# Eviction order on VectorE, roots and sums on ScalarE, and gates on GpSimd in a one-core decoder layer

## The chip, the cores and the metric

The kernel runs on one core of a Trainium2 chip. The metric is the time of one execution on the device, in microseconds. TensorE is PE in the rows, VectorE is DVE, ScalarE is ACT and GpSimd is POOL. All data of the part that matters is float32.

## What is computed

A decoder layer on x (4 x 512 tokens of width 512): attention to a memory of 512 rows with 8 heads of 128, iterated three times, then a product with a context through FP8 rounding, then a feed-forward block with block-shared exponents. The change lies in the attention:

```
Q = layernorm(hidden) @ Wq.T ;  K, V from layernorm(memory)
for _ in range(3):
    scores = einsum('bhsd,hnd->bhsn', xi, K) * beta
    w = entmax15(scores)              # square(clip(x - tau, 0)), sum over n is 1
    xi = einsum('bhsn,hnd->bhsd', w, V)
out = xi @ Wo.T
```

The reference finds tau by sorting. The kernel finds it by four improving steps: it clips the scores at a threshold, takes the sum and the sum of squares of what is left, and moves the threshold.

## The kernel before

`prepare` transposes weights and makes K, V and Q; `attend` holds the attention; `finish` holds the rest. In `attend` the 2048 tokens are worked in four quarters of 512. A quarter, a step and a head are one **chain** (96 chains), and a chain has four tiles of 128 tokens x 512 memory rows. The chains run through a pipeline of **slots**, one chain entering at each slot `g`, and each engine has a written program for a slot, in which the chains of ages 0 to 6 are served:

- age 0: TensorE makes four score tiles (L746, two PSUM banks); VectorE evicts each to `X` with its row maximum (L1026, `take_scores`), then sets the start threshold from the maxima (L1041, `start_tau`).
- ages 1 and 2 (the early steps): GpSimd clamps the tiles at the threshold into a ring of six buffers `pooled` (L650, `raise_to`); VectorE takes statistics of each (L1035, `take_pooled`), and a dozen small steps on 128x8 or 128x16 numbers (`early_program`) give the next thresholds. ScalarE gives the root and the fourth root (L824, L826).
- age 3: ScalarE clips and sums the tiles (L810), and squares and sums them (L813).
- age 4: ScalarE clips into `clipped` (L803), VectorE takes statistics (L1031). Ages 3 and 4 share the late steps (`late_program`: halves, denominator L998, numerator, reciprocal, division, move L1016), with a root on ScalarE (L820, `late_root`).
- age 5: GpSimd adds the threshold (L667) and clamps below zero (L671), giving the roots of the weights in `X`.
- age 6: TensorE transposes (L689, in two groups of eight), ScalarE squares into `wT` (L833), TensorE multiplies with the values (L757), ScalarE evacuates to `xi` or `xf` (L878) in the next slot.

In 48 of the slots 9 to 95 further work comes to TensorE: a query projection (L773, in blocks of eight slots, copied by ScalarE in L839) and an output projection (L787, halves in blocks of eight slots, added by VectorE in L1050 in every second one).

The order on VectorE in a slot is written out in `slot`: three evictions (`FIRST_SCORES`), the eight statistics of ages 1 and 2, then the fourth eviction, the start threshold, and four statistics of age 4. Between these main items the small steps are dealt out by tuples: `TAIL_AFTER` (the last six early steps, of the slot before), `LATE_AFTER` (the ten late steps) and `EARLY_AFTER` (the first six early steps). Entry i tells how many follow item i. Semaphores tie the engines, and an engine does its instructions strictly in the written order. GpSimd waits by way of a **gate**: `wait_for` waits for one semaphore and issues a 128x4 addition (L642), so that the passes behind it need no wait of their own. There are six gates a slot, among them two ahead of each group of four clamps: one for the threshold (`tau_started` or `early_steps`) and one for the ring (`pooled_used`). `run_slots` writes 15 slots, then a loop of three passes of 24 slots, then the rest.

Of the kernel before, what the change touches and what calls it, by code (L numbers as in the profile page):

```python
# [13 lines left out]
P = 128  # L14
# [17 lines left out]
QT = 4  # L32
# [24 lines left out]
POOL_RING = 6  # L57
# [8 lines left out]
EARLY_HEAD = 6  # L66
EARLY_AFTER = (2, 1, 1, 1, 1)
TAIL_AFTER = (2, 1, 1, 2)
LATE_AFTER = (1, 1, 1, 2, 0, 2, 1, 1, 1)
QPROJ = 18  # L70
# [444 lines left out]
def attend(nc, io, res):  # L515

    kT, v, wqT, woT, xi = res["kT"], res["v"], res["wqT"], res["woT"], res["xi"]
    with ExitStack() as ctx:
        def sb(name, shape, dt=F32):
            return ctx.enter_context(nc.sbuf_tensor(name, shape, dt))  # L520
# [18 lines left out]
        ntau = sb("a_ntau", [P, 2, 3, QT])  # L539
        gate, ones = sb("a_gate", [P, 6, QT]), sb("a_ones", [P, QT])  # L540
        early_sums, late_sums = sb("a_early_sums", [P, W, 2]), sb("a_late_sums", [P, 2, W, 2])
# [88 lines left out]
        def _(pool):  # L630
# [7 lines left out]

            def wait_for(kind, semaphore, count):

                pool.wait_ge(semaphore, count)
                pool.tensor_tensor(gate[:, kind, :], ones[:, :], ones[:, :], ALU.add)  # L642

            def raise_to(g, trip, j, n):


                if n + QT > POOL_RING:
                    wait_for(j - 1, pooled_used, before("pool", g, trip, n - before("pool", g) + QT - POOL_RING))
                for t in range(QT):
                    pool.tensor_scalar(pooled[:, (n + t) % POOL_RING, :], X[:, (g - j) % H, t, :], HUGE,  # L650
                                       tau[:, g % 2, j - 1, t:t + 1], ALU.min, ALU.max).then_inc(pooled_done, 1)

            def slot(g, trip):
                n = before("pool", g)
                if active(g, 1):
                    wait_for(2, tau_started, before("start", g, trip))
                    raise_to(g, trip, 1, n)
                    n += QT
                if active(g, 2):
                    wait_for(3, early_steps, early(g - 1, trip))  # L660
                    raise_to(g, trip, 2, n)
                if not active(g, WEIGHTS):
                    return
                c = (g - WEIGHTS) % H
                wait_for(4, late_steps, late(g - 1, trip))
                for t in range(QT):
                    pool.tensor_scalar(X[:, c, t, :], X[:, c, t, :], ntau[:, g % 2, 2, t:t + 1], 1.0,  # L667
                                       ALU.add, ALU.mult).then_inc(weights_added, 1)
                wait_for(5, weights_added, before("weights", g, trip, QT))
                for t in range(QT):  # L670
# [126 lines left out]
        def _(act):  # L797
# [7 lines left out]

            def sum_tile(g, trip, t):

                if before("sum", g) + t:
                    act.wait_ge(sum_steps, sums_made(g, trip, 2 * t))
                nc.scalar.activation(summed[:, :], X[:, (g - 3) % H, t, :], ACT.Relu, bias=ntau[:, g % 2, 0, t:t + 1],  # L810
                                     accum_out=late_sums[:, g % 2, t, 0:1]).then_inc(sum_steps, 1)
                act.wait_ge(sum_steps, sums_made(g, trip, 2 * t + 1))
                nc.scalar.activation(summed[:, :], summed[:, :], ACT.Square,  # L813
                                     accum_out=late_sums[:, g % 2, t, 1:2]).then_inc(sum_steps, 1)
# [7 lines left out]
            def early_root(g, trip):  # L822
                act.wait_ge(early_steps, early(g, trip, EARLY_ROOT))
                nc.scalar.activation(root[:, :], early_sums[:, :, 1], ACT.Sqrt).then_inc(rooted, 1)  # L824
                act.wait_ge(rooted, early_roots(g, trip, 1))
                nc.scalar.activation(quart[:, :], root[:, :], ACT.Sqrt).then_inc(rooted, 1)  # L826
# [14 lines left out]
            def slot(g, trip):  # L841
# [7 lines left out]
                if g >= H:  # L849
                    take_query(g - 1, trip)  # L850
                if active(g, VALUES):
                    square(g, trip, 1)
                if EVENTS["late"](g - 1):
                    late_root(g - 1, trip)
                if active(g, 3):
                    act.wait_ge(early_steps, early(g - 1, trip))
                    for t in range(0, 2):
                        sum_tile(g, trip, t)
                if active(g, 4):
# [3 lines left out]
                if active(g, 3):  # L863
                    sum_tile(g, trip, 2)
                if EVENTS["early"](g):
                    early_root(g, trip)
                if active(g, 3):
                    sum_tile(g, trip, 3)

# [15 lines left out]
        def _(vec):  # L885
# [175 lines left out]
            def slot(g, trip):  # L1061
# [3 lines left out]
                tiles = [(j, t) for j in EARLY if active(g, j) for t in range(QT)]  # L1065
                main += [lambda k=k, jt=jt: take_pooled(g, trip, *jt, k) for k, jt in enumerate(tiles)]
                if not active(g, 0):
# [8 lines left out]
                head = early_program(g, trip)[:EARLY_HEAD] if EVENTS["early"](g) else []  # L1076
                main = [lambda t=t: take_scores(g, trip, t) for t in range(FIRST_SCORES, QT) if active(g, 0)]
                if active(g, 0):
                    main.append(lambda: start_tau(g, trip))
                main += [lambda t=t: take_clipped(g, trip, t) for t in range(QT) if active(g, 4)]  # L1080
                k = o_half(g)
# [628 lines left out]
```

## Time and profile before

| | |
|---|---|
| time, median of 3 runs | 1826.53 us (1824.37 to 1830.91) |
| the profiled execution | 1828.49 us, span 1826.6 us, mean granted clock 0.896 |
| attention slots 9 to 95 | 206.71 to 1324.57 us, 1117.86 us |
| busy in the span | PE 79%, DVE 87%, ACT 71%, POOL 63% |

A row of the costliest groups or of a timeline names the line, the engine and the operation, then output <- input with shapes. In a timeline the first number is the start, the second the duration from the first to the last of the merged instructions, and the brackets hold the idle time of the engine before it and the instruction that ended it. Durations of neighbours overlap a little, so the distance between two starts tells what an instruction costs an engine. A slot is taken from one start of L1041 to the next; in windows the columns are the stretch, its length, and each engine's busy time in it.

### The profile page before, as it was taken

Reading aid. Unit: us, or ns where it says so; the run is one execution under the profiler, and the core shown is the slowest. Engines: PE = TensorE matmul, PEld = TensorE weight load, DVE = VectorE, ACT = ScalarE, POOL = GpSimd, SP = SyncE. Lnnn points to the kernel's source line nnn. Section 1 sums busy time; section 2 is a strip of 40 time slices with the busy share of each in tenths; the row PEclk is TensorE's granted clock in tenths of the full one; section 3 lists DMA queues with packets and bytes.
Section 4 is the critical chain, followed back from the end, with each engine's and each line's share of the span. In section 5 each row is a group of like instructions: output and inputs, shape, how many; then the busy total and the mean of one; then the engine's idle time right before and its main releaser. Section 6 shows DMA issues by size and latency. Waiting matters only on the chain. (4 is left out here: it accounts for less than half of the span.)

```text
span 1826.6 us, 25884 instructions
## 1 busy us (share of the span) xinstructions
PE 1438.8 (79%) x4964; PEld 695.0 (38%) x4984; DVE 1593.8 (87%) x4695; ACT 1298.8 (71%) x2809; POOL 1150.2 (63%) x2147
## 2 busy tenths in 40 slices
PE   6776888998899799889989979998769032218998
PEld 3522433454344344344445534443334011103443
DVE  5667888999999899999989999998955988999887
ACT  2226788999889899888889988888884042345665
POOL 0036788999899899889889998989862320020000
PEclk9888899999999999999989999999979556558999
DMA  7200000000000100000100000010021202000000
GB/s 242 115 0 25 22 1 1 1 1 24 1 1 2 48 1 1 24 1 1 49 1 2 1 1 1 1 47 1 1 93 69 92 1 101 26 0 0 29 28 36
DMA packets 20966, 49.99 MB, mean 27 GB/s; under 512 B 3776, under 2 KB 6336, under 8 KB 18368
## 3 DMA queue, kind: packets, MB, share of 16 engines
q1 hardware_dynamic: 16576, 45.62, 6.7%
q10 hardware_dynamic: 4224, 2.66, 0.5%
q14 instruction: 123, 1.01, 0.2%
q8 instruction: 43, 0.70, 0.2%
HBM read 36.72 MB, written 11.53 MB: 26 GB/s over the span
## 5 line engine op out<-in xcount | busy, mean ns | idle before, releaser
L650 POOL TENSOR_SCALAR a_pooled<-X,a_tau 128x512 f32<-128x512 f32 x768 | 518.4, 692 | 0.0
L1035 DVE BATCH_NORM_STATS2 a_state<-a_pooled 128x6 f32<-128x512 f32 x768 | 503.7, 686 | 1.5 <-POOL a_pooled L650 1.5
L746 PE MATMUL a_score_ps<-kT,xi 128*128 128x512 f32 x768 | 419.3, 663 | 78.3 <-DVE X L1026 43.1
L757 PE MATMUL a_value_ps<-a_wT,v 128*128 128x512 f32 x768 | 350.4, 599 | 0.0
L1026 DVE TENSOR_SCALAR_CACHE_REDUCE X<-a_score_ps 128x512 f32<-128x512 f32 x384 | 260.2, 678 | 99.9 <-PE a_score_ps L746 96.6
L689 PE MATMUL a_turn_ps<-a_ident,X 128*128 128x128 f32 x1536 | 254.1, 293 | 85.1 <-POOL X L671 59.4
L833 ACT ACTIVATE a_wT<-a_turn_ps 128x1024 f32<-128x1024 f32 x192 | 195.3, 1017 | 158.7 <-PE a_turn_ps L689 152.7
L810 ACT ACTIVATE a_summed<-X,a_ntau 128x512 f32<-128x512 f32 x384 | 273.4, 712 | 10.3 <-DVE a_ntau L955 7.1
L689 PEld LDWEIGHTS a_turn_ps<-a_ident,X 128*128 128x128 f32 x1536 | 182.0, 148 | 249.6 <-issue 142.5
L1031 DVE BATCH_NORM_STATS2 a_state<-a_clipped 128x6 f32<-128x512 f32 x384 | 257.9, 676 | 8.1 <-ACT a_clipped L803 8.1
L667 POOL TENSOR_SCALAR X<-X,a_ntau 128x512 f32<-128x512 f32 x384 | 259.5, 693 | 8.5
L813 ACT ACTIVATE a_summed<-a_summed 128x512 f32<-128x512 f32 x384 | 241.9, 630 | 12.1
L746 PEld LDWEIGHTS a_score_ps<-kT,xi 128*128 128x128 f32 x768 | 148.4, 211 | 263.1 <-DVE X L1026 117.2
L803 ACT ACTIVATE a_clipped<-X,a_ntau 128x512 f32<-128x512 f32 x384 | 244.3, 706 | 1.1 <-DVE a_ntau L1016 0.9
L671 POOL TENSOR_SCALAR X<-X 128x512 f32<-128x512 f32 x384 | 225.9, 616 | 7.0
L642 POOL TENSOR_TENSOR a_gate<-a_ones 128x4 f32<-128x4 f32 x575 | 110.3, 201 | 188.8 <-DVE a_ntau L955 67.0
L757 PEld LDWEIGHTS a_value_ps<-a_wT,v 128*128 128x128 f32 x768 | 140.9, 194 | 140.6 <-issue 118.6
L1581 PE MATMUL f_turn_ps<-f_ident,kT 128*128 128x128 bf16 x192 | 24.4, 298 | 112.4 <-DVE kT L1478 105.7
L773 PE MATMUL a_proj_ps<-a_zq,wqT 128*128 128x512 f32 x248 | 111.5, 592 | 0.0
L1432 POOL TENSOR_TENSOR raw<-raw,f_lnw 128x2048 f32<-128x2048 f32 x3 | 14.0, 4690 | 116.5 <-ACT raw L1374 116.5
L787 PE MATMUL a_proj_ps<-woT,a_xf 128*128 128x512 f32 x192 | 86.3, 592 | 0.0
L810 ACT ACTIVATION_READ_ACCUMULATOR a_summed<-X,a_ntau 128x1 f32 x384 | 72.1, 188 | 0.0
(198 smaller groups left out, 1852.9 us busy)
## 6 DMA issues: line engine op xcount, KB each, us to landing
raw<-in_L_ffn_W_dram SPq DMA_DIRECT2D x8, 1024.0 KB, 5.0
X<-in_x_dram SPq DMA_DIRECT2D x4, 1024.0 KB, 18.6
scratch_zT<-p_zT SPq DMA_DIRECT2D x4, 1024.0 KB, 4.4
a_zq<-scratch_zT SPq DMA_DIRECT2D x4, 1024.0 KB, 4.9
a_x<-in_x_dram SPq DMA_DIRECT2D x4, 1024.0 KB, 5.1
X<-in_ctx_dram SPq DMA_DIRECT2D x1, 4096.0 KB, 13.5
out_dram<-f_result SPq DMA_DIRECT2D x16, 256.0 KB, 2.0
scratch_x<-a_x SPq DMA_DIRECT2D x3, 1024.0 KB, 4.6
```

The costliest lines, as they stand in the source:

```text
L650: pool.tensor_scalar(pooled[:, (n + t) % POOL_RING, :], X[:, (g - j) % H, t, :], HUGE, tau[:, g % 2, j - 1, t:t + 1], ALU.min, ALU.max).th ...
L667: pool.tensor_scalar(X[:, c, t, :], X[:, c, t, :], ntau[:, g % 2, 2, t:t + 1], 1.0, ALU.add, ALU.mult).then_inc(weights_added, 1)
L671: pool.tensor_scalar(X[:, c, t, :], X[:, c, t, :], HUGE, 0.0, ALU.min, ALU.max)\
L689: last = pe.transpose(turn_ps[:, n % 2, t * P:(t + 1) * P], X[:, c, t, n * P:(n + 1) * P], ident[:, :])
L746: pe.matmul(score_ps[:, t % 2, :], xi[:, c, t * P:(t + 1) * P], kT[:, c, :], start=True, stop=True).then_inc(scores_done, 1)
L757: last = pe.matmul(value_ps[:, 0, :], v[:, n, c * HD:(c + 1) * HD], wT[:, n, :], start=n == 0, stop=n == NC - 1)
L803: nc.scalar.activation(clipped[:, n % RING, :], X[:, (g - 4) % H, t, :], ACT.Relu, bias=ntau[:, g % 2, 1, t:t + 1]).then_inc(clip_done, 1)
L810: nc.scalar.activation(summed[:, :], X[:, (g - 3) % H, t, :], ACT.Relu, bias=ntau[:, g % 2, 0, t:t + 1], accum_out=late_sums[:, g % 2, t, ...
L813: nc.scalar.activation(summed[:, :], summed[:, :], ACT.Square, accum_out=late_sums[:, g % 2, t, 1:2]).then_inc(sum_steps, 1)
L1026: vec.tensor_scalar(X[:, g % H, t, :], score_ps[:, t % 2, :], 1.0, None, ALU.mult, ALU.max, accum_out=zmax[:, t:t + 1]).then_inc(scores_ta ...
L1031: vec.bn_stats(late_stats[:, t, :], clipped[:, (before("clip", g) + t) % RING, :]).then_inc(clip_used, 1)
L1035: vec.bn_stats(early_stats[:, (j - 1) * QT + t, :], pooled[:, (before("pool", g) + k) % POOL_RING, :])\
```

## The change

VectorE: of the statistics of ages 1 and 2, two now stand ahead of the third eviction; the start threshold comes after the first statistic of age 4 and not ahead of it; the tuples are changed to match. ScalarE: the late root comes ahead of the second square of weights, the first sum pass of tile 0 also, the root and the fourth root of the early steps each stand between passes of tiles 2 and 3. GpSimd: one gate with both waits ahead of each group of clamps, four gates a slot for six.

```diff
-EARLY_AFTER = (2, 1, 1, 1, 1)
+EARLY_AFTER = (1, 1, 1, 1, 1, 1)
 TAIL_AFTER = (2, 1, 1, 2)
-LATE_AFTER = (1, 1, 1, 2, 0, 2, 1, 1, 1)
+LATE_AFTER = (1, 1, 1, 2, 2, 1, 1, 1)
...
-            def wait_for(kind, semaphore, count):
+            def wait_for(kind, *counts):
-                pool.wait_ge(semaphore, count)
+                for semaphore, count in counts:
+                    pool.wait_ge(semaphore, count)
                 pool.tensor_tensor(gate[:, kind, :], ones[:, :], ones[:, :], ALU.add)
-            def raise_to(g, trip, j, n):
+            def raise_to(g, trip, j, n, semaphore, count):
+                counts = [(semaphore, count)]
                 if n + QT > POOL_RING:
-                    wait_for(j - 1, pooled_used, before("pool", g, trip, n - before("pool", g) + QT - POOL_RING))
+                    counts.append((pooled_used, before("pool", g, trip, n - before("pool", g) + QT - POOL_RING)))
+                wait_for(j - 1, *counts)
...
                 if active(g, 1):
-                    wait_for(2, tau_started, before("start", g, trip))
-                    raise_to(g, trip, 1, n)
+                    raise_to(g, trip, 1, n, tau_started, before("start", g, trip))
                     n += QT
                 if active(g, 2):
-                    wait_for(3, early_steps, early(g - 1, trip))
-                    raise_to(g, trip, 2, n)
+                    raise_to(g, trip, 2, n, early_steps, early(g - 1, trip))
...
-                if active(g, VALUES):
-                    square(g, trip, 1)
                 if EVENTS["late"](g - 1):
                     late_root(g - 1, trip)
                 if active(g, 3):
-                    act.wait_ge(early_steps, early(g - 1, trip))
-                    for t in range(0, 2):
-                        sum_tile(g, trip, t)
+                    sum_first(g, trip, 0)
+                if active(g, VALUES):
+                    square(g, trip, 1)
+                if active(g, 3):
+                    sum_second(g, trip, 0)
+                    sum_first(g, trip, 1)
+                    sum_second(g, trip, 1)
                 if active(g, 4):
                     act.wait_ge(late_steps, late(g - 1, trip))
                     for t in range(QT):
                         clip(g, trip, t)
                 if active(g, 3):
-                    sum_tile(g, trip, 2)
+                    sum_first(g, trip, 2)
                 if EVENTS["early"](g):
                     early_root(g, trip)
                 if active(g, 3):
-                    sum_tile(g, trip, 3)
+                    sum_second(g, trip, 2)
+                if EVENTS["early"](g):
+                    early_quart(g, trip)
+                if active(g, 3):
+                    sum_first(g, trip, 3)
+                    sum_second(g, trip, 3)
...
-                main += [lambda k=k, jt=jt: take_pooled(g, trip, *jt, k) for k, jt in enumerate(tiles)]
+                stats = [lambda k=k, jt=jt: take_pooled(g, trip, *jt, k) for k, jt in enumerate(tiles)]
+                main = main[:2] + stats[:2] + main[2:] + stats[2:]
...
+                main += [lambda t=t: take_clipped(g, trip, t) for t in range(QT) if active(g, 4)]
                 if active(g, 0):
-                    main.append(lambda: start_tau(g, trip))
-                main += [lambda t=t: take_clipped(g, trip, t) for t in range(QT) if active(g, 4)]
+                    main.insert(2, lambda: start_tau(g, trip))
```

`sum_first` is the first pass of `sum_tile` (L810) and `sum_second` its second (L813); `early_root` and `early_quart` are the two halves of the former `early_root` (L824, L826). `sum_first` of tile 0 waits for `early_steps` itself.

## Rows read from the trace of the kernel before

**Rows 1.** Busy times and shares of the span, from the page.

```profile
PE 1438.8 (79%) x4964; PEld 695.0 (38%) x4984; DVE 1593.8 (87%) x4695; ACT 1298.8 (71%) x2809; POOL 1150.2 (63%) x2147
```

**Rows 2.** Windows: slots 9 to 95, the first and last projection block, a loop edge.

```profile
206.71:1324.57 1117.86, 1011.12 (x3166) 486.92 (x3166) 1039.77 (x3755) 979.38 (x2287) 1000.93 (x1915) 0.96 0.02 9
325.79:424.41 98.62, 96.61 (x315) 48.41 (x316) 94.59 (x346) 92.18 (x217) 91.86 (x177) 1.00 0.00 1
...
1104.06:1205.68 101.62, 99.55 (x315) 48.99 (x316) 97.14 (x348) 88.89 (x210) 92.05 (x177) 0.98 0.00 1
590.33:604.79 14.46, 11.59 (x39) 5.54 (x38) 12.55 (x45) 11.21 (x28) 11.53 (x23) 1.00 0.38 150
```

**Rows 3.** Windows of single slots: query, plain, output with VectorE's pass, low clock.

```profile
692.77:705.10 12.33, 12.27 (x41) 6.19 (x40) 11.83 (x44) 11.58 (x29) 11.49 (x23) 1.00 0.00 1
742.12:754.45 12.33, 9.73 (x33) 4.47 (x34) 11.82 (x45) 11.09 (x28) 11.48 (x23) 1.00 0.00 1
820.96:833.97 13.01, 12.81 (x41) 6.14 (x40) 12.74 (x46) 11.11 (x28) 11.60 (x23) 1.00 0.00 0
...
768.47:782.43 13.96, 11.42 (x33) 5.00 (x34) 11.83 (x44) 11.09 (x28) 11.52 (x23) 0.88 0.01 2
```

**Rows 4.** Timeline of POOL in a query slot.

```profile
708.91 0.35 POOL L642 TENSOR_TENSOR a_gate<-a_ones 128x4 f32<-128x4 f32 x2
709.25 2.71 POOL L650 TENSOR_SCALAR a_pooled<-X,a_tau 128x512 f32<-128x512 f32 x4
...
712.76 0.20 POOL L642 TENSOR_TENSOR a_gate<-a_ones 128x4 f32<-128x4 f32 x1 [0.56 <-DVE a_state L1035]
...
721.25 0.36 POOL L642 TENSOR_TENSOR a_gate<-a_ones 128x4 f32<-128x4 f32 x2
```

**Rows 5.** Timeline of DVE in the same slot.

```profile
710.34 0.69 DVE L1026 TENSOR_SCALAR_CACHE_REDUCE X<-a_score_ps 128x512 f32<-128x512 f32 x1 [0.47 <-PE a_score_ps L746]
...
711.10 0.70 DVE L1035 BATCH_NORM_STATS2 a_state<-a_pooled 128x6 f32<-128x512 f32 x1
...
711.99 1.29 DVE L1035 BATCH_NORM_STATS2 a_state<-a_pooled 128x6 f32<-128x512 f32 x2
```

**Rows 6.** Timeline of PE in the same slot.

```profile
708.12 1.32 PE L689 MATMUL a_turn_ps<-a_ident,X 128*128 128x128 f32 x8
709.28 1.88 PE L746 MATMUL a_score_ps<-kT,xi 128*128 128x512 f32 x4
711.00 1.04 PE L689 MATMUL a_turn_ps<-a_ident,X 128*128 128x128 f32 x8
```

**Rows 7.** Timeline of ACT: two sum tiles, and the second square.

```profile
700.76 0.71 ACT L810 ACTIVATE a_summed<-X,a_ntau 128x512 f32<-128x512 f32 x1
...
701.59 0.63 ACT L813 ACTIVATE a_summed<-a_summed 128x512 f32<-128x512 f32 x1
...
702.35 0.72 ACT L810 ACTIVATE a_summed<-X,a_ntau 128x512 f32<-128x512 f32 x1
...
712.07 1.02 ACT L833 ACTIVATE a_wT<-a_turn_ps 128x1024 f32<-128x1024 f32 x1 [0.56 <-PE a_turn_ps L689]
```

**Rows 8.** Timelines: the start threshold beside POOL at rest, and at work.

```profile
102.00 0.16 DVE L1041 TENSOR_SCALAR a_tau<-a_zmax 128x4 f32<-128x4 f32 x1
...
102.25 0.35 POOL L642 TENSOR_TENSOR a_gate<-a_ones 128x4 f32<-128x4 f32 x2 [7.36 <-DVE a_tau L1041]
...
705.10 0.50 DVE L1041 TENSOR_SCALAR a_tau<-a_zmax 128x4 f32<-128x4 f32 x1
...
705.55 0.69 POOL L667 TENSOR_SCALAR X<-X,a_ntau 128x512 f32<-128x512 f32 x1
```

**Rows 9.** Timelines of the engines in a slot with low clock.

```profile
772.59 3.58 PE L746 MATMUL a_score_ps<-kT,xi 128*128 128x512 f32 x4
...
774.54 0.69 DVE L1026 TENSOR_SCALAR_CACHE_REDUCE X<-a_score_ps 128x512 f32<-128x512 f32 x1 [1.37 <-PE a_score_ps L746]
...
777.07 1.02 ACT L833 ACTIVATE a_wT<-a_turn_ps 128x1024 f32<-128x1024 f32 x1 [2.68 <-PE a_turn_ps L689]
```

More of the change, by code:

```diff
@@ L539, in attend @@
         ntau = sb("a_ntau", [P, 2, 3, QT])
-        gate, ones = sb("a_gate", [P, 6, QT]), sb("a_ones", [P, QT])
+        gate, ones = sb("a_gate", [P, 4, QT]), sb("a_ones", [P, QT])
         early_sums, late_sums = sb("a_early_sums", [P, W, 2]), sb("a_late_sums", [P, 2, W, 2])
@@ L664, in slot @@
                 c = (g - WEIGHTS) % H
-                wait_for(4, late_steps, late(g - 1, trip))
+                wait_for(2, (late_steps, late(g - 1, trip)))
                 for t in range(QT):
@@ L668, in slot @@
                                        ALU.add, ALU.mult).then_inc(weights_added, 1)
-                wait_for(5, weights_added, before("weights", g, trip, QT))
+                wait_for(3, (weights_added, before("weights", g, trip, QT)))
                 for t in range(QT):
@@ L804, in clip, with sum_first, sum_second @@
                                      bias=ntau[:, g % 2, 1, t:t + 1]).then_inc(clip_done, 1)
-            def sum_tile(g, trip, t):
+            def sum_first(g, trip, t):
                 if before("sum", g) + t:
                     act.wait_ge(sum_steps, sums_made(g, trip, 2 * t))
+                if t == 0:
+                    act.wait_ge(early_steps, early(g - 1, trip))
                 nc.scalar.activation(summed[:, :], X[:, (g - 3) % H, t, :], ACT.Relu, bias=ntau[:, g % 2, 0, t:t + 1],
                                      accum_out=late_sums[:, g % 2, t, 0:1]).then_inc(sum_steps, 1)
+            def sum_second(g, trip, t):
                 act.wait_ge(sum_steps, sums_made(g, trip, 2 * t + 1))
@@ L824, in early_root, with early_quart @@
                 nc.scalar.activation(root[:, :], early_sums[:, :, 1], ACT.Sqrt).then_inc(rooted, 1)
+            def early_quart(g, trip):
                 act.wait_ge(rooted, early_roots(g, trip, 1))
```

## The prediction

> **What bounds the kernel now.** I read the busy shares first [rows 1]: VectorE leads with 87%, but no engine is full, so shares alone decide nothing. The windows come next: from slot 9 on, 87 head slots take 1117.86 us of the 1826.6 us span [rows 2]; everything the diff touches lies there and in the few slots before and after. Single slots [rows 3] show four kinds. A plain slot takes 12.33 us. A slot with a projection on TensorE takes 12.33 too, with TensorE busy for 12.27. In the output-projection blocks every second slot has one more VectorE pass and takes 13.01. And 21 slots without a projection (768.47 to 782.43 is one), in which the mean granted clock is 0.87 or 0.88, take 13.38 to 14.04 (288.8 us together).
>
> Then the timelines of one 12.33 us slot, to find the loop that closes. GpSimd stands once, 0.56 us, for VectorE's statistics [rows 4]. VectorE stands once, 0.47 us, at the third eviction, for TensorE's third score tile [rows 5]. TensorE can start that tile only behind the first eight transposes, whose last ones want GpSimd's last pass over the weights, over at about 708.93 [rows 4, 6]. So the loop is: weights done (708.93), transposes, third score (starts 709.28), third eviction (710.34), two statistics (711.10 and 711.99, the second over at 712.6), GpSimd let go (712.76), then 2.69 of clamps, a gate, 2.7, a gate, 2.3: weights done at 721.25, 12.32 us later. This sum is the slot, so this loop and no engine sets it.
>
> **VectorE's order.** The first two statistics go ahead of the third eviction. The loop above then has no TensorE in it: statistics 0 and 1 need only GpSimd's tiles 0 and 1, which come about 0.67 and 1.35 after the clamps start [rows 4]. Counting from GpSimd's weights done, T (708.93 in these rows), with 0.61 for a statistic, 0.60 for an eviction and 0.07 to 0.1 for a small step [rows 5]: the merged gate ends at T+0.17, tile 1 is there at T+1.5, statistic 1 ends at T+2.2, the last small steps of the thresholds at T+2.4. GpSimd's own four clamps last until T+2.9, so its 0.56 goes whole, with about 0.4 to spare. The eviction that now stands behind the statistics starts at T+2.5, and its score tile is done by about T+1.3 at full clock, so its 0.47 is gone as well. The score bank is freed 1.3 us later, but TensorE wants that bank only for the next head's tile 0, after the values: free.
>
> **GpSimd's gates.** Two gates ahead of the clamps last 0.35 [rows 4], one alone 0.20 before the next starts at 0.17: each of two merged pairs saves 0.17. GpSimd's slot becomes 12.33 - 0.56 - 0.34 = 11.43 us.
>
> **VectorE's threshold step.** Without its idle time VectorE's slot is 12.33 - 0.47 = 11.86 us. The start threshold (L1041) lasts 0.16 where GpSimd stands, and 0.50 where it works: there it ends at 705.60, and GpSimd's pass that began at 705.55 had just followed another [rows 8]. So 0.34 of the 11.86 is a wait for a pass of GpSimd, and 11.86 - 0.34 = 11.52 is what VectorE needs at least. Moved behind a statistic it lands, by my layout, at T+8.6, in the last of GpSimd's four passes that add the threshold (6.05 to 8.75). Bounds: nothing (in a gate) to about 0.6 (just behind a pass's start); I take 0.23, the fourth pass being near its end. VectorE's slot: 11.75, bounds 11.52 to 12.12. The Trainium skill (SBUF — State Buffer, Who interferes with whom) says that a plain tensor_scalar in a two-port mode and a GpSimd instruction exclude each other for the whole instruction; by it the move saves nothing of itself, only a change of phase does. The rows agree with it.
>
> The later places of the other steps are free: find_step, second and third thresholds keep statistics 0 and 1 as their neighbours; the weights' own move ends one statistic earlier in count, at T+5.4, and GpSimd asks for it at T+5.8. Early sums (the input of the early roots) come behind the third clipped statistic and no longer the second, 0.6 later.
>
> **ScalarE.** Late root and first sum pass now fill the time in which it waited 0.56 for the second transposes [rows 7], and each pass set between a sum and its square hides a semaphore's way: a sum and its square start 0.83 apart where the engine needs 0.62, a square and the next sum 0.76 [rows 7]. Three or four such gaps of 0.14 to 0.21 go, some 0.5 us. From 12.33 - 0.56 = 11.77 with a query copy it falls to about 11.3, without one to 10.8. Against that stand two waits: the late root wants sums that end at about T+2.5 (ScalarE could be there at T+2.0), and the early root wants sums that end at about T+10.1 (there at T+9.5). **Queued behind** the late root are sum 0 and the second square, and through it TensorE's last values; behind the early root are square 2, sum 3 and the next slot's first square, evacuation and query copy. The two waits, 0.5 and 0.6, are one: if ScalarE comes 0.6 later at the first it has no wait left there, and 10.8 + 0.6 = 11.4 is still under 11.75. So I cost them at nothing; unabsorbed, the slot is 10.8 + 1.1 = 11.9 and with the query copy 12.1 to 12.4.
>
> **TensorE.** Four matmuls of 512 columns take 1.72 (709.28 to 711.00), so 0.43 each [rows 6]; a projection slot has 24 of them, 10.3, with two groups of transposes. The second group takes about 0.87 (1.04 less the overlap of some 0.17 that the 1.88 of the scores shows against 1.72), the first 1.16 (708.12 to 709.28) since it waits for GpSimd. So 0.29 is waiting: 12.33 - 0.29 = 12.04 is the floor there, and such a slot can win 0.3 at most. In output blocks VectorE's pair is 2 x 11.75 + 0.7 = 24.2, so 12.1; I take 12.1 for all 48.
>
> **Slots with a low clock.** In one of them [rows 9] the third and fourth scores take 3.58 instead of 1.88, the third eviction stands 1.37, and ScalarE 2.68 for the transposes. Changed: the slow third tile ends at about T+2.1, before VectorE asks (T+2.5): nothing. The transposes end at T+4.8, ScalarE asks at T+3.4: 1.4 late, of which its slack (clips are wanted at T+7.9, there at T+7.1 otherwise) takes half. I keep 0.7 a slot; bounds 0 and today's 1.4 (13.75 mean against 12.33).
>
> **The sum.** Projection slots: 601.65 now (six blocks of eight; 98.62 first, 101.62 last [rows 2]), 48 x 12.1 = 580.8 after: -20.9. The three slots at the loop's edge (42.61 together, 14.46 the first [rows 2]) gain a plain slot's 0.6 each: -1.8. The other 36 (1117.86 - 601.65 - 42.61 = 473.6): 36 x 11.75 + 21 x 0.7 = 437.7: -35.9. Filling and draining wait on query copies behind ScalarE's slot and on its transposes; it is 0.5 shorter and the early root 0.6 later: -2, from -5 to +3. Together -60.6. The profiled execution took 1828.49 (span 1826.6), so 1768; the median of the three runs is 1826.53, so **1766**.
>
> **The rivals.**
> 1. ScalarE's two root waits add up instead of merging. Other slots 12.1: 36 x 12.1 + 14.7 = 450.3, -23.3 in place of -35.9: 1779; with low-clock slots at today's 1.4 as well: 1793. For it: both roots ask for sums that VectorE gives later in its order than today. Against: the slack above. Chance 0.12.
> 2. The threshold step meets a fresh pass of GpSimd every slot. VectorE's slot is 11.52 + 0.6 = 12.12, and no projection slot is under that: 36 x 12.12 + 14.7 = 451.0, -22.6 in place of -35.9: 1780. Chance 0.08. This is the shared-port rule of the Trainium skill's page above at its dearest.
> 3. The clock no longer falls, since TensorE's idle part of a slot shrinks from 2.6 (9.73 busy of 12.33 [rows 3]) to 2.0: 14.7 less, 1751. Chance 0.10. The Trainium skill (TensorE: Matmul & The Clock Gate, What's actually happening) says that activity is what releases the throttle; the projection slots, at 1.00, agree.
> 4. The stall only moves: VectorE now stands at statistics 0 and 1 for GpSimd's tiles, as long as it stood for the score tile. For it: VectorE would ask 0.1 before tile 0. Against: 0.47 is more than that. 1826. Chance 0.07.
> 5. Slower. The denominator of the late thresholds is queued behind the third eviction; with the clock at half during scores that tile is slow. If the clock falls in every slot without a projection (21 of 36 now), and the tile lands 1 us or more after statistic 1 has ended, each takes today's dearest 14.0: 39 x 14.0 = 546 against 516.2, +30, less 20.9: 1836. It decides when TensorE's transposes, not GpSimd, lag by that 1 us. Chance 0.08.
>
> **How the numbers follow.** Forecast 0.55 (its own range 1750 to 1785). Faster is the forecast with rivals 1 to 3: 0.85; a difference under 0.3%, about what a measurement of this kernel can tell, is rival 4: 0.07; slower 0.08. The low end adds 11.52 slots to rival 3, part of the way: 1745; the high end takes 12.12 slots, today's 1.4 in low-clock slots and 12.3 projection slots: 36 x 12.12 + 29.7 = 466.0 and 48 x 12.3 = 590.4, so -18.9 and 1807. Left out: rivals 4 and 5.
>
> **What would show it.** GpSimd without a wait for L1035; VectorE at the third eviction without a wait for L746 even at half clock; L1041 at 0.2 to 0.5; plain slots of 11.6 to 11.9, projection slots of 12.0 to 12.2 with TensorE busy throughout; ScalarE's wait for L689 near zero outside low-clock slots. The forecast is wrong if plain slots stay over 12.1, if ScalarE stands at both roots, or if more slots than 21 show a clock below 0.9.

## The result, and the profile after

The changed kernel takes 1755.64 us (median of 4 runs, 1750.08 to 1757.23) against 1826.31 us; the ratio is 0.9604, 95% interval 0.9576 to 0.9632. The forecast was 1766. The profiled execution took 1750.08 us with a span of 1748.2 us; it is the quickest of its four, so the sums below, made between the two profiled executions (-78.4 us), are 8 us larger than the medians' difference.

Busy times and shares from the page after, to set beside [rows 1]:

```profile
PE 1402.7 (80%) x4964; PEld 671.5 (38%) x4984; DVE 1582.2 (91%) x4695; ACT 1282.7 (73%) x2809; POOL 1113.4 (64%) x1956
```

191 instructions of GpSimd, its merged gates, are gone from the count. The windows of slots 9 to 95, of a plain slot and of a slot with a query projection, for [rows 2, 3] (the line numbers of the new kernel are some 1 to 15 higher):

```profile
743.45:755.27 11.82, 10.17 (x34) 4.34 (x32) 11.82 (x45) 10.91 (x28) 11.11 (x20) 1.00 0.00 0
635.36:647.86 12.50, 12.50 (x43) 6.33 (x42) 11.98 (x46) 11.72 (x29) 10.97 (x20) 1.00 0.01 2
202.26:1249.17 1046.91, 977.76 (x3166) 464.79 (x3164) 1031.63 (x3755) 964.85 (x2288) 967.58 (x1740) 1.00 0.03 9
```

In a plain slot VectorE is busy from end to end: 11.82 of 11.82. Before, no engine was. And the granted clock of TensorE is 1.00 in every one of the 87 slots; before, 24 had a lower one, 21 of them among the 36 other slots and three in the blocks of eight. Projection slots are uneven (11.83, 12.50, 11.99), but their blocks of eight are even (96.2 to 96.7 us).

The waits between 250 and 1230 us:

```profile
POOL a_gate L643 <- DVE a_ntau L969: 51.6, 81, 2.8
...
ACT a_root L829 <- DVE a_early_sums L942: 25.9, 76, 0.4
...
ACT a_root_l L825 <- DVE a_late_sums L1001: 21.2, 44, 0.9
```

GpSimd, which stood 0.56 for a statistic, now stands about as long (51.6 us in 81 waits) for the third threshold, which VectorE gives: it waits for the engine that is the bound. ScalarE stands at both roots, 0.3 to 0.5 each time, and has room for it (busy 10.91 in the plain slot above).

Now VectorE's timeline in a plain slot, from the first eviction to the third, and GpSimd's beside it:

```profile
733.90 0.67 DVE L1040 TENSOR_SCALAR_CACHE_REDUCE X<-a_score_ps 128x512 f32<-128x512 f32 x1
734.50 0.08 DVE L1040 DVE_READ_ACCUMULATOR X<-a_score_ps 128x1 f32 x1
734.50 0.15 DVE L951 SCALAR_TENSOR_TENSOR a_fall<-a_root,a_state 128x8 f32<-128x8 f32 x1
734.57 0.61 DVE L954 TENSOR_TENSOR a_state<-a_root,a_quart 128x8 f32<-128x8 f32 x1
735.10 0.15 DVE L989 COPY a_late_means<-a_state 128x8 f32<-128x8 f32 x1
...
735.86 0.15 DVE L993 TENSOR_TENSOR a_late_squares<-a_state,a_late_means 128x8 f32<-128x8 f32 x1
...
737.55 0.68 DVE L1040 TENSOR_SCALAR_CACHE_REDUCE X<-a_score_ps 128x512 f32<-128x512 f32 x1
738.16 0.08 DVE L1040 DVE_READ_ACCUMULATOR X<-a_score_ps 128x1 f32 x1
738.16 0.15 DVE L1012 SCALAR_TENSOR_TENSOR a_den<-a_root_l,a_late_sums 128x8 f32<-128x8 f32 x1
...
743.45 0.15 DVE L1055 TENSOR_SCALAR a_tau<-a_zmax 128x4 f32<-128x4 f32 x1
```

```profile
734.47 2.70 POOL L653 TENSOR_SCALAR a_pooled<-X,a_tau 128x512 f32<-128x512 f32 x4
...
740.76 2.69 POOL L668 TENSOR_SCALAR X<-X,a_ntau 128x512 f32<-128x512 f32 x4
743.53 0.20 POOL L643 TENSOR_TENSOR a_gate<-a_ones 128x4 f32<-128x4 f32 x1
```

The third eviction and the denominator stand for nothing. The start threshold (L1055) lasts 0.15 and not 0.50: it begins as GpSimd's last addition ends (740.76 and 2.69). But the root minus the fourth root (L954) lasts 0.61, and the next step starts 0.53 later where 0.08 is usual. It ends at 735.18, and GpSimd's first clamp, which began at 734.47 and takes a quarter of the 2.70, ends at about the same time. In a plain slot of the kernel before the same step took 0.16:

```profile
745.90 0.16 DVE L940 TENSOR_TENSOR a_state<-a_root,a_quart 128x8 f32<-128x8 f32 x1
```

By the distance to the next start, which tells what a step costs, VectorE lost 0.29 at the start threshold in the slot of [rows 8] (0.40 where 0.11 is usual; 0.24 in the mean of the plain slots at full clock) and loses 0.45 at the roots now.

By stretches, between the two profiled executions, in us:

| | before | after | measured | forecast |
|---|---|---|---|---|
| 48 slots with a projection | 601.65 | 577.47 | -24.2 | -20.9 |
| 3 slots at the loop's edge | 42.61 | 43.26 | +0.7 | -1.8 |
| 36 other slots | 473.60 | 426.18 | -47.4 | -35.9 |
| all else (filling 4.5, from slot 96 on 3.0) | | | -7.5 | -2 |
| together | | | -78.4 | -60.6 |

The clock has a large part in this. At 12.33 us each the 36 other slots would have taken 443.9 before, so 29.7 of their 47.4 us are slots with a low clock that are gone, and 17.7 are the shorter slot. Why the slots at the loop's edge gained nothing stays open.

### The profile page after: what moved, and what is told of

Read it like the earlier page. It is cut to its first block and busy times, and to the rows that moved or that the text cites. A ratio compares the mean times of both kernels' runs of the same rounds, so it can differ in the third digit from the quotient of the medians.

```text
span 1748.2 us, 25668 instructions
## 1 busy us (share of the span) xinstructions
PE 1402.7 (80%) x4964; PEld 671.5 (38%) x4984; DVE 1582.2 (91%) x4695; ACT 1282.7 (73%) x2809; POOL 1113.4 (64%) x1956
## 5 line engine op out<-in xcount | busy, mean ns | idle before, releaser
L747 PE MATMUL a_score_ps<-kT,xi 128*128 128x512 f32 x768 | 400.0, 629 | 58.3 <-ACT xi L846 26.9
L758 PE MATMUL a_value_ps<-a_wT,v 128*128 128x512 f32 x768 | 354.7, 604 | 0.0
L690 PE MATMUL a_turn_ps<-a_ident,X 128*128 128x128 f32 x1536 | 233.9, 283 | 62.5 <-POOL X L672 30.5
L813 ACT ACTIVATE a_summed<-X,a_ntau 128x512 f32<-128x512 f32 x384 | 274.6, 715 | 8.9 <-DVE a_ntau L969 5.7
L1045 DVE BATCH_NORM_STATS2 a_state<-a_clipped 128x6 f32<-128x512 f32 x384 | 262.9, 692 | 12.2 <-ACT a_clipped L804 12.2
L690 PEld LDWEIGHTS a_turn_ps<-a_ident,X 128*128 128x128 f32 x1536 | 176.8, 143 | 206.8 <-issue 92.9
L747 PEld LDWEIGHTS a_score_ps<-kT,xi 128*128 128x128 f32 x768 | 134.6, 195 | 241.5 <-DVE X L1040 117.5
L758 PEld LDWEIGHTS a_value_ps<-a_wT,v 128*128 128x128 f32 x768 | 135.8, 192 | 150.0 <-issue 99.8
L643 POOL TENSOR_TENSOR a_gate<-a_ones 128x4 f32<-128x4 f32 x384 | 76.0, 198 | 145.4 <-DVE a_ntau L969 88.1
L818 ACT ACTIVATION_READ_ACCUMULATOR a_summed<-a_summed 128x1 f32 x384 | 72.1, 188 | 0.0
```

The costliest lines, as they stand in the source:

```text
L690: last = pe.transpose(turn_ps[:, n % 2, t * P:(t + 1) * P], X[:, c, t, n * P:(n + 1) * P], ident[:, :])
L747: pe.matmul(score_ps[:, t % 2, :], xi[:, c, t * P:(t + 1) * P], kT[:, c, :], start=True, stop=True).then_inc(scores_done, 1)
L758: last = pe.matmul(value_ps[:, 0, :], v[:, n, c * HD:(c + 1) * HD], wT[:, n, :], start=n == 0, stop=n == NC - 1)
L1045: vec.bn_stats(late_stats[:, t, :], clipped[:, (before("clip", g) + t) % RING, :]).then_inc(clip_used, 1)
```

## The experiments

Ratios are to the kernel before, of runs on the same chip, with 95% intervals. Slot times are distances between two starts of the start threshold in the trace, and the time given for plain slots is the usual one at full clock.

**VectorE's order alone.** From the kernel before:

```diff
-LATE_AFTER = (1, 1, 1, 2, 0, 2, 1, 1, 1)
+LATE_AFTER = (1, 1, 1, 2, 2, 1, 1, 1)
...
-                main += [lambda k=k, jt=jt: take_pooled(g, trip, *jt, k) for k, jt in enumerate(tiles)]
+                stats = [lambda k=k, jt=jt: take_pooled(g, trip, *jt, k) for k, jt in enumerate(tiles)]
+                main = main[:2] + stats[:2] + main[2:] + stats[2:]
```

> The kernel before with VectorE's order alone changed: statistics 0 and 1 ahead of the third eviction, late steps dealt out to match. Start threshold, ScalarE and GpSimd stay as before. Theory: the loop through TensorE is open, but the denominator now comes right behind the third eviction, about 3.1 us after the weights are done, while the late root still stands behind the second square, at about 4.1 us. VectorE then stands 0.9 us for the root each slot; plain slots 12.2 to 12.5 us, 1805 to 1830 us in all. Rival (the order on VectorE is the whole gain): plain slots of 11.9, 1755 to 1770.

Measured: 1873.45 us, ratio 1.0261 (1.0240 to 1.0281). Slower than any theory gave. Plain slots take 12.91. The waits from 250 to 1300 us, and the denominator's row in one slot:

```profile
POOL a_gate L642 <- DVE a_ntau L1016: 85.4, 79, 3.0
DVE a_den L998 <- ACT a_root_l L820: 85.3, 79, 3.0
```

```profile
709.89 0.17 DVE L998 SCALAR_TENSOR_TENSOR a_den<-a_root_l,a_late_sums 128x8 f32<-128x8 f32 x1 [0.84 <-ACT a_root_l L820]
```

The two waits are one loop: weights done, transposes, scores, transposes, second square, late root, denominator, move (L1016), GpSimd's weights. It runs through TensorE like the loop that was opened, and through the third and fourth scores as well. The wait at the root was expected and has the size expected (0.84); the slot was put 0.4 to 0.7 too short, since the move then comes to GpSimd a microsecond late (85.4 us in 79 slots), which had not been counted.

**All but VectorE's order.** The changed kernel with the same lines put back:

```diff
-LATE_AFTER = (1, 1, 1, 2, 2, 1, 1, 1)
+LATE_AFTER = (1, 1, 1, 2, 0, 2, 1, 1, 1)
...
-                stats = [lambda k=k, jt=jt: take_pooled(g, trip, *jt, k) for k, jt in enumerate(tiles)]
-                main = main[:2] + stats[:2] + main[2:] + stats[2:]
+                main += [lambda k=k, jt=jt: take_pooled(g, trip, *jt, k) for k, jt in enumerate(tiles)]
```

> The changed kernel with the third eviction put back ahead of the statistics. Theory: the loop weights done, transposes, third score, third eviction, two statistics, clamps, weights is closed again and sets 12.0 to 12.35 us a plain slot (the gate merged behind it saves at most 0.17); 1805 to 1825 us. Rival (the loop was not the bound, the start threshold and ScalarE were): under 1775.

Measured: 1824.14 us, ratio 0.9972 (0.9959 to 0.9985), plain slots 12.36, and 28 of the 87 slots with a low clock. The waits again show both halves of the old loop:

```profile
POOL a_gate L643 <- DVE a_state L1049: 112.7, 82, 3.2
...
DVE X L1040 <- PE a_score_ps L747: 68.6, 85, 2.1
```

So the loop through the third score is the bound when it is closed, whatever ScalarE and the gates do.

**ScalarE's order of before** in the changed kernel:

```diff
+                if active(g, VALUES):
+                    square(g, trip, 1)
                 if EVENTS["late"](g - 1):
                     late_root(g - 1, trip)
                 if active(g, 3):
-                    sum_first(g, trip, 0)
-                if active(g, VALUES):
-                    square(g, trip, 1)
-                if active(g, 3):
-                    sum_second(g, trip, 0)
-                    sum_first(g, trip, 1)
-                    sum_second(g, trip, 1)
+                    for t in range(0, 2):
+                        sum_first(g, trip, t)
+                        sum_second(g, trip, t)
...
                     sum_first(g, trip, 2)
+                    sum_second(g, trip, 2)
                 if EVENTS["early"](g):
                     early_root(g, trip)
-                if active(g, 3):
-                    sum_second(g, trip, 2)
-                if EVENTS["early"](g):
                     early_quart(g, trip)
```

> The changed kernel with ScalarE's order of before. Theory: VectorE stands for the late root behind the second square as in the first of these runs; plain slots 12.0 to 12.4, 1790 to 1820 us. Rival (ScalarE's order is off the path): plain slots stay at 11.83, 1756 us.

Measured: 1840.93 us, ratio 1.0073 (1.0055 to 1.0090), plain slots 12.78, longer than either theory gave, with the standing for the late root that was expected, here 0.84:

```profile
617.30 0.17 DVE L1008 SCALAR_TENSOR_TENSOR a_den<-a_root_l,a_late_sums 128x8 f32<-128x8 f32 x1 [0.84 <-ACT a_root_l L825]
```

So without ScalarE's order the other parts together make the kernel slower than it was.

**Two edits alone.** The kernel before with VectorE's order and this:

```diff
-                if active(g, VALUES):
-                    square(g, trip, 1)
                 if EVENTS["late"](g - 1):
                     late_root(g - 1, trip)
+                if active(g, VALUES):
+                    square(g, trip, 1)
```

> The kernel before with two edits alone: statistics 0 and 1 ahead of the third eviction on VectorE, and the late root ahead of the second square on ScalarE. Theory: each of the two moves opens one loop through TensorE and either alone leaves the other closed; together they give nearly the whole gain: plain slots are VectorE's 11.52 and one wait for GpSimd of 0 to 0.5, 11.6 to 12.0, 1750 to 1775 us. Rival (the split sum passes and the split roots carry a part of their own): plain slots over 12.1, 1785 us or more.

Measured: 1774.57 us, ratio 0.9716 (0.9692 to 0.9739), plain slots 12.07. One edit costs 2.6%, the two together gain 2.8%. The time is at the upper end of what was expected and the slot just over it, since one wait for GpSimd was counted and two came. VectorE is busy throughout a plain slot, and the two waits stand in the start threshold and at the roots:

```profile
453.05 0.41 DVE L940 TENSOR_TENSOR a_state<-a_root,a_quart 128x8 f32<-128x8 f32 x1
...
461.25 0.57 DVE L1041 TENSOR_SCALAR a_tau<-a_zmax 128x4 f32<-128x4 f32 x1
```

**The start threshold's operand at a stride of two words,** in the kernel before:

```diff
-        zmax = sb("a_zmax", [P, QT])
+        zmax = sb("a_zmax", [P, QT, 2])
```

> The kernel before with the row maxima at a stride of two words, so that the start threshold's operand is not contiguous. Theory: if contiguity is what lets that step collide with GpSimd, its 0.50 falls to 0.16; and since a loop through GpSimd and TensorE sets the slot, not VectorE, VectorE only stands 0.8 instead of 0.47 at the third eviction and the time stays at 1826 within 0.3%. Rival (VectorE's own length sets the slot): 0.34 a slot less, 1797 us.

Measured: 1830.19 us, ratio 1.0016 (1.0002 to 1.0031): no change worth the name. But this decides nothing on what VectorE's length is worth, since the wait did not go:

```profile
L1041 DVE TENSOR_SCALAR a_tau<-a_zmax 128x4 f32<-128x4 f32 x81 | 38.2, 471 | 0.0
```

The mean over the slots from about 250 us on is 471 ns with the stride and 472 without. That contiguity matters for this step is refuted.

**The start threshold at its old place** in the changed kernel:

```diff
-EARLY_AFTER = (1, 1, 1, 1, 1, 1)
+EARLY_AFTER = (2, 1, 1, 1, 1)
...
+                if active(g, 0):
+                    main.append(lambda: start_tau(g, trip))
                 main += [lambda t=t: take_clipped(g, trip, t) for t in range(QT) if active(g, 4)]
-                if active(g, 0):
-                    main.insert(2, lambda: start_tau(g, trip))
```

> The changed kernel with the start threshold back ahead of the first statistic of age 4 and its small steps dealt out as before. Theory: VectorE sets the plain slots, so its 0.14 of waiting between two small steps comes back, and a wait for GpSimd's pass of 0 to 0.5 by the phase: plain slots 11.97 to 12.3, 1762 to 1775 us; early sums come one statistic sooner, so ScalarE's wait for them (27 us in all now) goes, which is worth nothing. Rival (the two waits on GpSimd's port trade places and their sum stays): 1756.

Measured: 1752.57 us, ratio 0.9560 (0.9539 to 0.9581), plain slots 11.84: the rival was right. The start threshold waits again, the roots less:

```profile
440.55 0.51 DVE L1055 TENSOR_SCALAR a_tau<-a_zmax 128x4 f32<-128x4 f32 x1
444.34 0.26 DVE L954 TENSOR_TENSOR a_state<-a_root,a_quart 128x8 f32<-128x8 f32 x1
```

By itself this part of the change is worth nothing that these intervals can tell. But ten of the 87 slots show a low clock here, and none did in the changed kernel, although the plain slots are as long (11.84 and 11.83).

**The fourth root in PSUM:**

```diff
-        root_l = psum("a_root_l", 1)[:, 0, 0:W]
+        roots = psum("a_root_l", 1)
+        root_l, quart = roots[:, 0, 0:W], roots[:, 0, W:2 * W]
...
-                nc.scalar.activation(quart[:, :], root[:, :], ACT.Sqrt).then_inc(rooted, 1)
+                nc.scalar.activation(quart, root[:, :], ACT.Sqrt).then_inc(rooted, 1)
```

> The changed kernel with the fourth root written to PSUM instead of SBUF, so that VectorE's step root minus fourth root (L954, 0.61 us beside a pass of GpSimd, 0.15 without) has one operand in SBUF and not two. Theory: those 0.45 us are a wait for GpSimd's pass and go; VectorE sets the plain slots, which fall from 11.83 to about 11.4; projection slots stay at TensorE's 12.05; 39 slots x 0.43 = 17 us less than the changed kernel, 1739 us. Rival 1 (the wait moves to another step or to GpSimd, as it moved from the start threshold): plain slots 11.6 to 11.83, 1747 to 1756. Rival 2 (the step is slow by itself): still 0.6, no change.

Measured: 1732.48 us, ratio 0.9454 (0.9439 to 0.9470), the quickest of all, 22 us under the changed kernel. The step falls to 163 ns in the mean, and not since GpSimd is elsewhere: its first clamp began 0.09 earlier and was under way, as in the changed kernel.

```profile
449.42 2.72 POOL L654 TENSOR_SCALAR a_pooled<-X,a_tau 128x512 f32<-128x512 f32 x4
...
449.51 0.16 DVE L955 TENSOR_TENSOR a_state<-a_root,a_root_l 128x8 f32<-128x8 f32 x1
```

(The row calls the fourth root `a_root_l`, since it now lies in that PSUM tile.) The windows of a plain slot, of a slot with a projection and of slots 9 to 95 are:

```profile
446.56:457.97 11.41, 10.04 (x34) 4.37 (x32) 11.41 (x46) 10.95 (x28) 11.16 (x21) 1.00 0.00 0
351.76:363.81 12.05, 12.05 (x41) 6.21 (x40) 11.48 (x45) 11.41 (x28) 11.31 (x21) 1.00 0.01 2
201.88:1230.93 1029.05, 968.98 (x3166) 467.64 (x3164) 1002.83 (x3756) 967.27 (x2288) 969.19 (x1741) 1.00 0.03 10
```

VectorE bounds the plain slots and TensorE these projection slots, each busy from end to end. The forecast was 17 us less. The 36 other slots give 12.7 of the 22 (three of them take 12.4 us), the six blocks of projection slots, which were forecast to stay, 4.6 (572.8 instead of 577.5), and the rest lies outside these slots and between runs.

**Six gates** instead of four in the changed kernel:

```diff
-                counts = [(semaphore, count)]
+                wait_for(j + 3, (semaphore, count))
                 if n + QT > POOL_RING:
-                    counts.append((pooled_used, before("pool", g, trip, n - before("pool", g) + QT - POOL_RING)))
-                wait_for(j - 1, *counts)
+                    wait_for(j - 1, (pooled_used, before("pool", g, trip, n - before("pool", g) + QT - POOL_RING)))
```

> The changed kernel with six gates a slot on GpSimd instead of four. Theory: GpSimd has 0.47 us of waiting a slot now, so two gates of 0.17 are covered: 1756 us within 0.3%. Rival (each gate stands in a loop with VectorE): 0.17 to 0.34 in each of 39 plain slots, 1762 to 1769.

Measured: 1743.96 us, ratio 0.9522 (0.9503 to 0.9541), quicker than with four. Both theories missed it. To rule out the chip, the changed kernel was measured once more:

> The changed kernel itself, beside the next ones on one chip. Both theories: plain slots 11.83, ratio to the kernel before 0.957 to 0.963. If it comes to 0.952 instead, the gain of the six-gate kernel was one of the chip and not of the gates.

It gave 1754.19 us, ratio 0.9611 (0.9589 to 0.9634), so six gates are quicker, by 0.6% by the times and 0.9% by the ratios. In a plain slot of 11.60 the step at the roots is down to 0.17, and another small step waits, the one that brings sums to the same unit:

```profile
452.33 0.17 DVE L953 TENSOR_TENSOR a_state<-a_root,a_quart 128x8 f32<-128x8 f32 x1
454.79 0.39 DVE L1006 TENSOR_SCALAR a_late_sums<-a_late_sums 128x4 f32<-128x4 f32 x1
```

**Six gates and the fourth root in PSUM:**

> The kernel with the fourth root in PSUM, with six gates instead of four. Theory: the six-gate kernel was faster than the changed one only because its GpSimd passes lie otherwise in time and shortened the wait of root minus fourth root from 0.45 to 0.22; without that wait the gates are worth nothing or cost a little: plain slots 11.40, 1732 us within 0.3%. Rival (later clamps help by themselves): 1720 to 1727.

Measured: 1740.09 us, ratio 0.9536 (0.9514 to 0.9559), plain slots 11.65. Without the wait at the roots the two gates cost 8 us, more than was allowed for, and this is no work of GpSimd's: they shift one of its passes over the same small step,

```profile
454.71 0.43 DVE L1007 TENSOR_SCALAR a_late_sums<-a_late_sums 128x4 f32<-128x4 f32 x1
```

which lasts 0.15 in the changed kernel and 0.19 with the fourth root in PSUM and four gates. The plain slots of six kernels follow one sum: 11.38 us (VectorE's steps without any wait: 11.83 less 0.45) plus, for three colliding steps, what the next start comes late, plus 0.11 where the first two small steps of the early program stand side by side and the second waits for the first. The changed kernel comes out at 11.83 because the 11.38 was taken from it; the other five test the sum:

| kernel | start threshold | roots | same unit | side by side | sum | slot |
|---|---|---|---|---|---|---|
| fourth root in PSUM | 0 | 0 | 0.03 | 0 | 11.41 | 11.41 |
| six gates | 0 | 0 | 0.23 | 0 | 11.61 | 11.60 |
| fourth root in PSUM, six gates | 0 | 0 | 0.28 | 0 | 11.66 | 11.65 |
| changed | 0 | 0.45 | 0 | 0 | 11.83 | 11.83 |
| changed, old threshold place | 0.30 | 0.09 | 0 | 0.11 | 11.88 | 11.84 |
| two edits | 0.36 | 0.24 | 0 | 0.11 | 12.09 | 12.07 |

(The kernel before does not belong here: a loop set its slot.)

**One more statistic a slot** in the changed kernel:

```diff
+                if active(g, 0) and active(g, 4):
+                    main.append(lambda: vec.bn_stats(idle_out[:, :], v[:, 0, 0:N]))
```

> The changed kernel with one more statistic of 0.6 us a slot at VectorE's end, on data that is there (its result is not used). Theory that the falls of the clock went because a plain slot is 11.83 and no longer 12.33: at 12.43 a plain slot they come back, 15 to 25 slots of over 13 us, 1815 to 1835 us. Rival (they went because the third and fourth scores no longer wait for work queued behind GpSimd, so TensorE's idle stretches are split otherwise): none or few, 39 x 0.6 + 48 x 0.5 = 47 more than 1756, so 1795 to 1805 us.

Measured: 1769.27 us, ratio 0.9657 (0.9638 to 0.9677). Both theories missed: most plain slots take 11.96, not 12.43, and the step at the roots falls to a mean of 245 ns where it was 503, so the 0.6 of work moved it out from under GpSimd. The slots were thus not as long as the question on the clock wanted, but ten of them, 12.62 to 13.39 us long, show a low clock all the same.

**Two more statistics, fourth root in PSUM,** where no wait at the roots can give way:

> The kernel with the fourth root in PSUM and two more statistics a slot (0.6 us each) at VectorE's end, their results not used. Plain slots become 12.6, longer than those of the kernel before (12.33), with the new order. Theory (the clock fell since the loop made TensorE wait in one piece ahead of the transposes and scores, not since slots were long): fewer than 6 slots of over 13.4; 39 x 1.2 + 48 x 0.55 = 73 more than 1732, so 1800 to 1810. Rival (slot length alone decides): 15 slots or more with a low clock, 1820 to 1840.

Measured: 1833.63 us, ratio 1.0047 (1.0031 to 1.0063). Plain slots take 12.53, and 26 of the 87 windows show a low clock, as this one does:

```profile
254.54:267.85 13.31, 11.22 (x34) 5.32 (x32) 12.61 (x47) 10.96 (x27) 11.12 (x21) 0.87 0.01 2
```

Count and time are those of the rival; the slots with a low clock are only 13.3 long, so few pass the 13.4 by which they were to be told. With the new order and slots as long as before's, the clock falls again, and the theory that the new order keeps it up is refuted. TensorE does the same matmuls in a plain slot as without the pads; only its idle part is longer. But that slot length alone decides, as the rival says, does not hold either. By run, with the most frequent plain slot at full clock:

| kernel | plain slot | of 87 slots, low clock |
|---|---|---|
| fourth root in PSUM | 11.41 | 0 |
| six gates, without and with the fourth root in PSUM | 11.60, 11.65 | 0, 0 |
| changed, both profiles | 11.83 | 0 |
| changed, old threshold place | 11.84 | 10 |
| changed, one statistic more | 11.96 | 10 |
| two edits | 12.07 | 7 |
| before, without and with the stride of two words | 12.33, 12.33 | 24, 26 |
| changed without VectorE's order | 12.36 | 28 |
| fourth root in PSUM, two statistics more | 12.53 | 26 |
| changed, ScalarE's order of before | 12.78 | 22 |
| VectorE's order alone | 12.91 | 17 |

Short slots go with a full clock, but two kernels with slots of 11.83 and 11.84, in which TensorE is busy 10.23 us, differ by ten falls. What sets them off stays open.

## Why the prediction was right, and where it was off

The forecast of 1766 with a range of 1745 to 1807 held 1755.64, and the bound was named rightly: a loop through GpSimd, TensorE and VectorE. By its steps:

- **The loop** was read rightly: closing it again brings 1824 us. VectorE's waits for score tiles between 250 and 1230 us are 7.4 us in all after, and were 52.4 between 250 and 1300 before.
- **ScalarE's order** was priced wrongly. The step that failed is the section on ScalarE: it took that order for some 0.5 us of hidden ways and for work that fills a wait, on an engine off the path. It is half of what opens the loops. With the denominator right behind the third eviction, a late root behind the second square closes a second loop through TensorE, and the kernel is 0.7% (with the other parts of the change) or 2.6% (with VectorE's order alone) slower than before. Since the change had both halves, the forecast did not suffer for it.
- **A sign of being wrong that came:** ScalarE does stand at both roots, which the prediction named as one. It costs nothing, since ScalarE has the room (10.91 of 11.82 busy in the plain slot shown); this is how the two waits were costed, though the sign said otherwise.
- **VectorE's slot**: forecast 11.75, measured 11.83, and that they are so near is luck. In the mean of the plain slots VectorE was busy 11.8 before. The start threshold's wait of 0.24 went whole, where the forecast left 0.23; it came 0.5 later than laid out, when GpSimd's additions were over. Two dependent small steps, L912 and L916, gave 0.10, as the clipped statistic now parts them, and the end of L979 0.08, behind which VectorE used to stand for the score tile; the forecast left both out. Against them 0.45 came at the roots, where the kernel before lost nothing in its plain slots. The page named for the start threshold (the Trainium skill, SBUF — State Buffer, Who interferes with whom) also says that a VectorE instruction with two SBUF inputs contends with GpSimd's reads. Root minus fourth root is one, and the runs agree: 0.61 with both in SBUF, 0.16 with one in PSUM, beside a clamp each time. The slot's other small steps with two inputs have one in PSUM, where the kernel keeps `a_state` and `a_root_l`, and L993 lasts 0.15 beside the clamps. I had applied that section to one step of the slot only.
- **The gates**: "each of two merged pairs saves 0.17" holds for GpSimd's own length, which was not the bound, and the kernel is 10 us slower for it (1754 and 1756 against 1744).
- **TensorE's floor** of 12.04 is 12.05 where TensorE is busy throughout (the projection slot with the fourth root in PSUM). The projection slots came to 12.03 in the mean, forecast 12.1.
- **The low clock**: the largest miss. 21 slots at 0.7 were kept; none was left, which was rival 3 (0.10). That is 14.7 of the 18 us between sum and measurement. The outcome of rival 3 came, but its reason, TensorE's smaller idle part, is not shown: the idle part of a plain slot is 1.6 us in the changed kernel and with the old threshold place, where the clock fell ten times. Nor were the projection slots all at 1.00, as that rival has it: three of the 48 were at 0.87 or 0.88 (the last block of [rows 2] has 0.98), and some 4.6 of the 24.2 us won in those slots are theirs. When the clock does fall, the delay can show in the slot behind: in the kernel of two edits that one takes up to 1.35 more, with the old threshold place about 0.1. In slots of 12.53 the slot itself takes 0.8 more.

The slot of a fall and the next one, first in the kernel of two edits, then with the threshold at its old place:

```profile
241.92:253.99 12.07, 10.85 (x31) 4.83 (x32) 12.04 (x45) 9.72 (x24) 11.44 (x23) 0.86 0.00 1
253.99:267.41 13.42, 10.86 (x35) 4.66 (x34) 12.47 (x45) 12.65 (x30) 11.45 (x23) 1.00 0.01 1
...
440.55:452.39 11.84, 10.68 (x31) 4.85 (x32) 11.80 (x45) 9.85 (x25) 11.14 (x21) 0.86 0.00 1
452.39:464.30 11.91, 10.99 (x35) 4.61 (x35) 11.80 (x45) 11.81 (x29) 11.13 (x21) 1.00 0.00 0
```

- **Filling**: -2 was taken, -7.5 came, 4.5 of it before slot 9. Which of the edits gives it was not tried by itself.

## What to carry to other kernels

Where a loop through several engines sets a period, follow the new order once round every engine before pricing a move: opening one loop can close the next, and an edit that loses alone can be half of a gain. When one engine becomes the bound, read the duration of each of its smallest steps against its own best case; a wait inside an instruction shows as busy time and in no list of waits. An operand moved to PSUM removed such a wait here, where changes of order only moved it.

## What was not expected of the hardware

- A small step of VectorE (128x4 or 128x8) that lasts 0.15 us can last up to 0.61 where a pass of GpSimd is under way, and ends about when the pass does. It was seen in three steps: a subtraction of two SBUF tiles, and an addition and a scaling of one SBUF tile by a constant. A stride of two words did not keep it off, in the start threshold (471 ns against 472) or in the scaling (0.39 to 0.43, whose operand always has one). The 128x8 steps with two inputs, one of them in PSUM, stood beside the same passes and lasted 0.15 to 0.17, and a reciprocal in place on an SBUF tile (L1019) 0.18.
- Such waits are set by phase and move: adding 0.6 us of work to VectorE lengthened its slot by 0.13, and taking two gates of 0.2 from GpSimd lengthened it by 0.23.
- TensorE's granted clock stayed at 2.4 GHz in all 87 slots of five profiles with plain slots of 11.4 to 11.83 us, and fell to 1.2 GHz for a part of 7 to 28 slots in the kernels with plain slots of 11.84 us and more. The step from none to ten lies between 11.83 and 11.84 us, with TensorE busy 10.23 in both, so neither the length of the slot nor TensorE's idle part explains it.
